# Bands in one transfer of 112 rows, and a reordered start, in a two-layer sign convolution

### What does this kernel compute?

```python
def _L0_conv_ref(x, kernel):
    xq = ste_sign(x)                 # +1 where x >= 0, else -1
    kq = ste_sign(kernel)
    kh, kw, C, mult = kernel.shape
    rhs = kq.reshape(kh, kw, 1, C * mult)
    return jax.lax.conv_general_dilated(xq, rhs, window_strides=(1, 1), padding='SAME', feature_group_count=C, ...)

def _gn(v, G=32, eps=1e-5):
    B_, H_, W_, C_ = v.shape
    g = v.reshape(B_, H_, W_, G, C_ // G)
    m = jnp.mean(g, axis=(1, 2, 4), keepdims=True)
    s = jnp.var(g, axis=(1, 2, 4), keepdims=True)
    return ((g - m) / jnp.sqrt(s + eps)).reshape(v.shape)

x = x + _L0_conv_ref(_gn(x), L0_conv_kernel)
x = x + _L1_conv_ref(_gn(x), L1_conv_kernel)
```

### What does the change do?

The row of taps is written 31 times to DRAM, four blocks of 28 partitions are read from it with the first copy moved by 28 bytes from block to block, and so the bands of a group (or of a layer, for the first group) are one transfer of 112 rows and no longer four of 28. The zeros ahead of the first convolution keep their 28 and 3 matmuls and get 3 more that wait for pair 1; the one ahead of the second goes. The mean of pair 0 is brought ahead of the last quarter of the second convolution. VectorE sums image 9 between the signs and the additions of pair 1, instead of ScalarE, and the waits of a mean for VectorE's sums are for the sum that it uses.

```diff
--- before.py
+++ after.py
@@ -48,7 +48,8 @@
 REGION = GROUP_BANDS + M - PITCH + 1
 ROW_W = M + REGION
 BAND_RING = 4
-COPIES = 28
+BLOCK, BLOCKS = 28, 4
+COPIES = BLOCK + BLOCKS - 1
 PAIR = 2
 PAIRS = ITEMS // PAIR
 GROUP_PAIRS = N // PAIR
@@ -67,7 +68,8 @@
 STORE_ROWS_PAIRS = {2: 0, 3: 6}
 LOAD_BANDS_PAIRS = {2: 6, 3: 12}
 FIRST_LOAD_BANDS_PAIR, STORE_ROWS_BEHIND = 0, 6
-WARM_UP = (28, 3, 1)
+WARM_UP = (28, 3, 0)
+LANDED_WARM_UP = 3
 LAST_WARM_UP = 3
 WARM_W = 512
 RING = 2
@@ -75,7 +77,7 @@
 SUMS = 8
 CONSTANTS = 11
 FIRST_ONES = 5
-DVE_SUMMED = (1, 3, 5)
+DVE_SUMMED = (1, 3, 5, 9)
 EDGE_SUMS, NEXT_SUMS = 3, 4
 FIRST_FILLS = 4
 AVERAGERS = 2
@@ -273,12 +275,11 @@
 
             return rows_stored[g % ROW_TILES], DMA * (g // ROW_TILES + 1)
 
-        def load_bands(queue, g, first, end, signal, partitions=range(0, H, COPIES)):
-
-            for h in partitions:
-                src = bass.AP(band_rows.tensor, g * ROW_W + M + 1 - h + first,
-                              [[GROUPS * ROW_W - 1, COPIES], [1, end - first]])
-                queue.dma_start(bands[h:h + COPIES, g % BAND_RING, first:end].bitcast(BYTE), src).then_inc(signal, DMA)
+        def load_bands(queue, g, first, end, signal):
+
+            src = bass.AP(band_rows.tensor, g * ROW_W + M + 1 + first,
+                          [[GROUPS * ROW_W - BLOCK, BLOCKS], [GROUPS * ROW_W - 1, BLOCK], [1, end - first]])
+            queue.dma_start(bands[0:H, g % BAND_RING, first:end].bitcast(BYTE), src).then_inc(signal, DMA)
 
         def load_first_sums(queue, first, end, signal):
             flat = first_sums[:, :, :, :, :].rearrange("p l c d t -> p (l c d t)")
@@ -615,6 +616,8 @@
                 take_means(p)
                 for half in range(HALVES):
                     bit1(p, half)
+                if p == 1:
+                    sum_image(9)
                 for part in vector_parts(p):
                     add(p, part)
         @block.tensor
@@ -647,8 +650,8 @@
                 if p + SLOTS < PAIRS:
 
                     pe.wait_ge(image_sum_ready, act_summed((p + SLOTS + 1) * PAIR - 1))
-                    if p == 0:
-                        pe.wait_ge(dve_sum_ready, len(DVE_SUMMED))
+                    if (p + SLOTS) * PAIR + 1 in DVE_SUMMED:
+                        pe.wait_ge(dve_sum_ready, DVE_SUMMED.index((p + SLOTS) * PAIR + 1) + 1)
                     where, what = means1_and_carried(p), pair_sums[:, p % SUMS, :]
                 else:
                     where, what = means1(p), pair_sums[:, p % SUMS, 0:PAIR]
@@ -672,9 +675,9 @@
                 if p == 0 and part == 0:
                     pe.wait_ge(constants_set, CONSTANTS)
                     if layer == 1:
-                        pe.wait_ge(layer1_loaded, (H // COPIES + 1) * DMA)
+                        pe.wait_ge(layer1_loaded, 2 * DMA)
                 if layer == 0 and p % GROUP_PAIRS == 0 and part == 0:
-                    pe.wait_ge(bands_loaded[g], (H // COPIES + (LAYERS if g else 1)) * DMA)
+                    pe.wait_ge(bands_loaded[g], (1 + (LAYERS if g else 1)) * DMA)
                 for c in channels:
                     for dx in range(TAPS):
                         at = ((layer * GROUP + c) * TAPS + dx) * PITCH
@@ -698,6 +701,8 @@
             bring_own_mean0(0)
             bring_own_mean0(1)
             warm_up(WARM_UP[1])
+            pe.wait_ge(loaded[1], DMA)
+            warm_up(LANDED_WARM_UP)
             for part in range(len(PARTS)):
                 conv(0, 0, part)
                 if part == 0:
@@ -705,8 +710,9 @@
                     bring_own_mean0(3)
             warm_up(WARM_UP[2])
             for part in range(len(PARTS)):
+                if part == len(PARTS) - 1:
+                    bring_means(0)
                 conv(0, 1, part)
-            bring_means(0)
             for p in range(PAIRS):
                 for part in range(len(PARTS)):
                     if p == PAIRS - 2 and part == len(PARTS) - 1:
```

### Where does the old version spend its time?

The page is one execution under the profiler, slowest core; times in us unless marked ns, Lnnn a source line. Parts: engine busy times, 40 slices in busy tenths (PEclk is TensorE's granted clock), DMA queues, the critical chain, the costliest instruction groups (busy, mean ns, idle before and its releaser), DMA issues.

```text
span 185.0 us, 5413 instructions; the slowest of 8 cores (182.0 to 185.0 us)
## 1 busy us (share of the span) xinstructions
PE 169.3 (92%) x1643; PEld 153.8 (83%) x1643; DVE 164.6 (89%) x306; ACT 151.8 (82%) x293; POOL 108.3 (59%) x160
## 2 busy tenths in 40 slices
PE   6969697999999999999999999999999999999900
PEld 2348587999999999999999999999999999999700
DVE  6975687999999999999999999999999999999920
ACT  3725789999999999999999999999999999956200
POOL 3795743686666666666566666666666666661400
PEclk9996999999999999999999999999999999999995
DMA  5999999999999999999999999999999999998681
GB/s 137 241 252 253 253 282 253 282 254 243 329 323 288 359 333 278 356 317 251 357 347 329 336 322 301 290 306 360 340 340 312 344 397 363 355 334 304 226 268 47
DMA packets 9740, 54.85 MB, mean 296 GB/s; under 512 B 1619, under 2 KB 1622, under 8 KB 9714
## 3 DMA queue, kind: packets, MB, share of 16 engines
q1 hardware_dynamic: 9472, 54.13, 94.6%
q10 hardware_dynamic: 242, 0.41, 0.6%
HBM read 28.19 MB, written 26.31 MB: 295 GB/s over the span
## 4 chain that ended last, share of the span: by engine, by line
PE 80%; DMA 5%; issue 3%; ACT 3%; DVE 3%; SPq 1%; ACTq 0%; POOL 0%; DVEq 0%; POOLq 0%
PE slots L681 77%; PE slots L655 3%; DMA bands<-band_rows 2%; DMA band_rows<-rows 2%; ACT unread L455 1%; ACT unread L465 1%; DVE pairs L612 1%; DMA row_taps<-k 1%; DVE signs L605 1%; SPq L281 1%; DVE rows L266 0%; PE slots L641 0%; ACT compared L492 0%; DVE means L597 0%; DVE row_taps L545 0%
## 5 line engine op out<-in xcount | busy, mean ns | idle before, releaser
L681 PE MATMUL slots<-signs,bands 113*128 113x224 bf16 x1536 | 157.4, 260 | 3.7 <-DVE signs L605 2.3
L681 PEld LDWEIGHTS slots<-signs,bands 113*128 113x128 fp8e4 x1536 | 144.9, 99 | 12.0 <-issue 4.7
L605 DVE SCALAR_TENSOR_TENSOR signs<-slots,pairs 112x448 bf16<-112x448 f32 x128 | 79.3, 683 | 0.5 <-PE slots L655 0.4
L612 DVE TENSOR_TENSOR pairs<-pairs,slots 112x448 f32<-112x448 f32 x126 | 71.9, 616 | 0.0
L455 ACT ACTIVATE unread<-pairs 112x896 bf16<-112x896 f32 x61 | 57.3, 947 | 2.9 <-DMA pairs<-x 1.5
L465 ACT ACTIVATE unread<-slots 112x896 bf16<-112x896 f32 x60 | 54.4, 912 | 5.3 <-PE slots L681 4.7
L429 POOL TENSOR_SCALAR steep<-pairs,means 112x896 bf16<-112x896 f32 x30 | 30.3, 1011 | 33.4 <-DVE means L597 33.4
L492 ACT ACTIVATE compared<-pairs,means 112x896 bf16<-112x896 f32 x30 | 31.0, 1035 | 3.2 <-DVE means L597 3.2
L369 POOL TENSOR_SCALAR signs<-steep 112x896 bf16<-112x896 bf16 x30 | 28.4, 948 | 4.6 <-POOL steep L429 4.6
L369 POOL TENSOR_SCALAR signs<-compared 112x896 bf16<-112x896 bf16 x30 | 28.6, 952 | 0.0
L386 POOL TENSOR_TENSOR pair_sums<-pair_sums,conv_sums 112x2 f32<-112x2 f32 x30 | 5.8, 195 | 16.8 <-ACT unread L465 16.8
(11 more groups left out here) (41 smaller groups left out, 30.2 us busy)
## 6 DMA issues: line engine op xcount, KB each, us to landing
pairs<-x SPq DMA_DIRECT2D x32, 784.0 KB, 26.8
out<-pairs SPq DMA_DIRECT2D x30, 784.0 KB, 27.1
bands<-band_rows SPq DMA_DIRECT2D x12, 148.7 KB
out<-pairs SPq DMA_DIRECT2D x3, 392.0 KB, 5.2
band_rows<-rows SPq DMA_DIRECT2D x4, 152.2 KB
out<-pairs ACTq DMA_DIRECT2D x1, 392.0 KB, 7.5
bands<-band_rows SPq DMA_DIRECT2D x4, 74.6 KB
bands<-band_rows SPq DMA_DIRECT2D x4, 74.2 KB
```

Of the source, the lines that this page charges most:

```text
L605: nc.vector.scalar_tensor_tensor(sign_of(1, i, channels), slot_of(i)[:, channels, :], minus_mean1(i), item(i)[:, channels, :], ALU.subtrac ...
L612: nc.vector.tensor_tensor(where, where, taken, ALU.subtract).then_inc(added, 1)
L681: last = nc.tensor.matmul(slots[:, p % SLOTS, c, 0:PAIR * W], bands[:, g % BAND_RING, at:at + M], signs[layer][:, p % RING, c, :, dx:dx + ...
```

### How long did it take before?

| what | before |
|---|---|
| time, median of 3 runs | 188.32 us (188.04 to 190.23) |
| time of the profiled execution | 186.91 us |
| span of its slowest core (cores: 182.0 to 185.0) | 185.0 us |
| TensorE busy (matmuls) | 169.3 us, 92% |
| VectorE busy | 164.6 us, 89% |
| ScalarE busy | 151.8 us, 82% |
| GpSimd busy | 108.3 us, 59% |
| share of TensorE in the chain that ended last | 80% |
| mean granted clock of TensorE on that core | 0.979 |

### Faster or slower?

The changed kernel takes 225.72 us, the kernel before 188.52 us in the same comparison, far slower. The profiled execution took 222.54 us, with a span of 221.0 us on its slowest core (216.2 to 221.0 over the eight cores).

A forecast was written before the change was run, and what follows sets the result against it. TensorE and VectorE were taken as full from about 31 us, no engine before. Of 2.1 us at the start 1.5 were taken, plus 0.2 to 0.4 from image 9: 1.8 us less, 186.5 us, range 185.0 to 188.4.

The forecast's parts named there:

- One transfer for the bands saves three issues, so they may land before the two signs are made.: At the start: bands may land before pair 0's signs at 12.08 us; first convolution up to 0.65 us earlier than 12.73.
- the case against it: Pair 2 still lands at 17.1 us, clock falls, VectorE's sum holds pair 1's additions: half a microsecond more, about 188.9 us.
- The matmuls on zeros fill the idle time ahead of the first convolution, the clock holds, 1.5 us less.: Zeros after pair 1 fill 1.49 us idle; if the clock holds, the first convolution's last 18 matmuls take 1.5 us less.
- the forecast pace: First convolution, if the clock holds: its last 18 matmuls take 1.9 us, not 3.36.
- Of the gain at the start only 1.4 us can be passed on, as the first mean also waits for the sum of image 5; 1.5 us are taken.: First mean, at 19.66 us: image 5's sum ended at 18.27, limiting the 2.1 us gain unless pair 2 lands earlier.
- The sum of image 9 on VectorE instead of ScalarE leaves 0.2 to 0.4 us.: Mean at 31.23 us: its 1.00 us wait goes, but a 1.09 us sum fills VectorE's 1.29 us idle; 0.2 to 0.4 left.
- The additions were held as foreseen: On VectorE near 31.66 us: the 1.09 us sum of image 9 makes its additions come later.
- A gain in the start moves the whole rest.: From about 31 us TensorE and VectorE are both full, so a gain or loss in the start moves the whole rest.
- the 1.8 us of the sum: Whole kernel: total forecast gain, 1.5 us from the start plus 0.2 to 0.4 us from image 9's sum.

### Why was the prediction wrong?

The prediction was 186.5 us, range 185.0 to 188.4; the measured time is 225.72 us. The main cause is the shape of two kinds of transfers. The taps and the rows for the bands were given 31 rows instead of 28, and 31 has no divisor that lets them be spread: in the trace after, their first store lands in one share and no longer in 14, and while it is under way the transfers use 6.7% of the 16 DMA engines, one engine, at 20 GB/s. The bands, read as 4 blocks of 28, land in four shares and add their bytes to few engines. With 32 rows and 16 blocks of 7, and everything else of the change kept (the mended kernel below), the time was 185.86 us, 36.7 us less than the 222.54 us of the changed kernel's profiled execution. Taken singly, and each time against 185.86, the 31 rows cost 17.6 us (203.43) and the 4 blocks 14.5 us (200.33). And 31 rows alone, put into the kernel before, took 204.67 us against 188.56.

Both together cost 4.6 us more than the two added, although the bytes that they put on the fullest engine simply add (0.71 and 0.46 MB). One reading fits, but was not tested: each alone first uses up the room that the fullest engine has in the mended kernel. Its 3.41 MB are 174 us there, an estimate at 19.6 GB/s (54.85 MB over 16 engines at 94.6% of 185.0 us before), in a span of 184.3 us.

How one slow engine holds the whole kernel: each pair lands in sixteen shares, and has landed when its last share has. Behind the store of rows, fifteen shares of pair 1 had landed by 13.88 us and the last at 19.19 us, where all sixteen were there at 10.71 us before; halfway through the run a pair had fifteen by 111.92 us and the last at 129.20 us. By bytes the fullest engine carries 4.58 MB; over the span of 221.0 us that is 20.7 GB/s, the rate that one engine showed alone. So one engine was full nearly throughout, while the average of the sixteen fell from 94.6% to 78.4%. The prediction read on the page only that TensorE and VectorE are full after 31 us; that the DMA queue was at 94.6%, so that an uneven spread had little room, was on the page too and was not used.

The steps of the prediction:

- *One transfer for the bands saves three issues, so they may land before the two signs are made.* This is the step that failed. It counted three issues saved, 0.3 to 0.4 us each in the trace before, and took the flight of the transfers as unchanged, without a reason. The bands landed at 26 us, not before 12.1. The taps took 5.71 us instead of 1.95 and the store of rows 9.54 instead of 2.82. No term of the sum held these; the case against it, 188.9 us, held none either. And with the transfers mended the bands still came no earlier: over the eight cores the first convolution started at 13.69 us on average, and at 13.21 before.
- *The matmuls on zeros fill the idle time ahead of the first convolution, the clock holds, 1.5 us less.* In the changed kernel the zeros that wait for pair 1 ran at 19.3 us and TensorE idled 5.50 us behind them. In the mended kernel it depends on the core: where the bands came 0.28 us after the zeros, the granted clock stayed at 1.00, the higher level (2.4 GHz), and the first mean (of pair 0's result) ran at 17.43 us; where they came 2.48 us after them, it was 0.50, the lower level (1.2 GHz), and the first mean ran at 22.64. The kernel before had 19.66 on its slowest core. The matmuls ran at the forecast pace on four of the eight cores (36 in 3.64 to 3.73 us), but not on the one that sets the end.
- *Of the gain at the start only 1.4 us can be passed on, as the first mean also waits for the sum of image 5; 1.5 us are taken.* The sum took 0.1 us more than its own bound. On the slowest core of the mended kernel nothing was passed on: its third mean ran at 33.39 us against 31.23 before. Over the eight cores its first mean ran 0.2 us later on average (19.94 us and 19.77).
- *The sum of image 9 on VectorE instead of ScalarE leaves 0.2 to 0.4 us.* From the first mean to the third the mended kernel took 10.75 us on its slowest core, the kernel before 11.57: 0.8 us, with the early first mean in it. The additions were held as foreseen, by 0.20 us of TensorE's time.
- *A gain in the start moves the whole rest.* The mended kernel is 2.7 us faster than the kernel before by the medians (ratio 0.987, 0.981 to 0.993). That this is close to the 1.8 us of the sum is luck. Over the eight cores of the two profiled executions its third mean ran 0.8 us earlier on average (30.95 us and 31.73), but its last addition no earlier (177.75 and 177.65). Shorter is the time from the last addition to the end: 4.5 us on average and not 6.2, on the slowest cores 4.2 and not 8.2. In the kernel before the shares of the last store landed up to 4.3 us apart, in the mended kernel at most 1.6. That rows and bands go over 16 engines instead of 14 does not explain it well: the fullest engine carries 3.41 MB instead of 3.43, about 1 us at 20 GB/s by estimate, and on the slowest core before four shares of the last store were late, not fourteen. This cause stays open.

### What carries over to other kernels?

Before changing the row count of a transfer, look at the outermost count of both sides: here 28 rows landed in 14 shares, 32 rows and 16 blocks of 7 in 16, 31 rows in one, and a leading dimension of 4 left four. Three copies more of a row, for three transfers fewer, were to bring at most 0.65 us at the first convolution; the profiled execution rose from 186.91 to 222.54 us. And read the mean busy share of the DMA engines with care: here the mean fell while everything waited for transfers, because one engine was full, and a queue at 94.6% had little room for an uneven spread.

### What did the runs show of the hardware that was not expected?

A transfer of 174 KB from 32 rows landed in 5 us and one of 169 KB from 31 rows in 9.5 us, one engine passing 20 GB/s. The slow transfer does not only delay those who wait for it: of a pair of 784 KB issued behind it on the same queue fifteen of sixteen shares had landed by 13.88 us and the last only at 19.19 us, 8.5 us later than before.
